# Loads of the first stage: packed constants, later matrices, and the own chunk's z products spread over six tiles

## What was changed

The 13 transfers of constants become four: one with the decay logits and the exponents, one with the two bf16 matrices, one with all other f32 constants, one with `exin`. The three small steps on the decay rates go from VectorE to GpSimd. The matrices are built by VectorE after the 11th tile of rows and by ScalarE after the 10th, and TensorE waits for them only ahead of the first state product. There are two buffers of `xnT`. The 64 products of an own chunk are issued in six pieces: 10 to 11 behind each of the second to the sixth tile after it, and the last 10 at the next own tile. ScalarE's copies of the quarters to `z` come about a tile later in its order. The last chunk's state products come after the products of `pppad`.

```diff
-    xnT = at("xnT", [128, D], BF16, 192 * K)
+
+    xnT = [at(f"xnT{i}", [128, D], BF16, (188 + 4 * i) * K) for i in range(2)]
...
-        def own_z(j, q):
-            m = 4 * j + q
-            pe.wait_ge(ac_xt, 2 * j + 2)
-            pe.wait_ge(dv_wz, DC)
-            if m >= 2:
-                pe.wait_ge(ac_z, m - 1)
-            for c in range(DC):
-                ins = pe.matmul(pz[m % 2][:, :], xnT[:, c * 128:(c + 1) * 128],
+
+        def own_z(j, first, last):
+            for i in range(first, last):
+                q, c = i // DC, i % DC
+                m = 4 * j + q
+                if i == 0:
+                    pe.wait_ge(ac_xt, 2 * j + 2)
+                    pe.wait_ge(dv_wz, DC)
+                if c == 0 and m >= 2:
+                    pe.wait_ge(ac_z, m - 1)
+                ins = pe.matmul(pz[m % 2][:, :], xnT[j % 2][:, c * 128:(c + 1) * 128],
                                 wz[:, c * D + q * 512:c * D + (q + 1) * 512],
                                 start=(c == 0), stop=(c == DC - 1))
-            ins.then_inc(pe_z, 1)
-
-        def own_state(j):
-            pe.wait_ge(ac_z, 4 * j + 4)
-            for s in range(4):
-                ins = pe.matmul(pcl[s][0:68, :], clpad[:, 64 - 4 * j:132 - 4 * j],
-                                z[j][:, s * 512:(s + 1) * 512], start=(j == 0), stop=False)
-            ins.then_inc(pe_cl, 1)
-
-        pe.wait_ge(s_const, 16 * 11)
-        pe.wait_ge(dv_set, 1)
+                if c == DC - 1:
+                    ins.then_inc(pe_z, 1)
+
+        def own_state(j, s):
+            pe.wait_ge(ac_z, 4 * j + s + 1)
+            ins = pe.matmul(pcl[s][0:68, :], clpad[:, 64 - 4 * j:132 - 4 * j],
+                            z[j][:, s * 512:(s + 1) * 512], start=(j == 0), stop=(j == TC - 1))
+            if s == 3 or j == TC - 1:
+                ins.then_inc(pe_cl, 1)
+
         for n in range(NX):
             kind, i = XTILES[n][1:]
             back = [n - a for a in OWN_AT if a <= n]
             j, d = len(back) - 1, back[-1] if back else None
             if kind == "O":
                 if j:
-                    own_state(j - 1)
+                    own_z(j - 1, 54, 64)
+                else:
+                    pe.wait_ge(s_const, 16 * 3)
                 own_transposes(j, 0)
                 continue
             if d == 1:
                 own_transposes(j, 1)
             prev_sums(n)
-            if d is not None and 2 <= d <= 5:
-                own_z(j, d - 2)
-        own_state(TC - 1)
+            if d == 1 and j:
+                if j == 1:
+                    pe.wait_ge(dv_set, 1)
+                for s in range(4):
+                    own_state(j - 1, s)
+            if d is not None and d >= 2:
+                own_z(j, 0 if d == 2 else 11 * d - 23, 11 * d - 12)
+        own_z(TC - 1, 54, 64)
...
-                ins = pe.matmul(pcl[s][0:68, :], pppad[:, c * 68:(c + 1) * 68],
-                                wz[:, c * D + s * 512:c * D + (s + 1) * 512],
-                                start=False, stop=(c == DC - 1))
-            ins.then_inc(pe_cl, 1)
+                pe.matmul(pcl[s][0:68, :], pppad[:, c * 68:(c + 1) * 68],
+                          wz[:, c * D + s * 512:c * D + (s + 1) * 512], start=False, stop=False)
+            own_state(TC - 1, s)
...
-        dv.wait_ge(s_lam, 32)
-        dv.tensor_scalar(lam_s[:, 0:5], lam_s[:, 0:5], -80.0, None, ALU.max).then_inc(dv_lam, 1)
-        dv.wait_ge(ac_lam, 1)
-        dv.tensor_scalar(lnl[:, :], lnl[:, :], 1.0, None, ALU.add).then_inc(dv_lam, 1)
-        dv.wait_ge(ac_lam, 2)
-        dv.tensor_scalar(lnl[:, :], lnl[:, :], -1.0, None, ALU.mult).then_inc(dv_lam, 1)
...
-            if n == 0:
+            if n == 1:
                 weights_of_earlier()
-            if n == 2:
+            if n == 10:
...
-            dv.wait_ge(pe_cl, TC + s + 1)
+            dv.wait_ge(pe_cl, TC + s)
...
-        ac.dma_start(out=lam_s[:, :], in_=lamin[:, :]).then_inc(s_lam, 16)
-        ac.dma_start(out=expo_s[:, :], in_=expoin[:, :]).then_inc(s_lam, 16)
-        for dst, src in ((h128_s, h128in), (i128b_s, i128bin), (i128f_s, i128fin), (td_s, tdin),
-                         (mge_s, mgein), (rend_s, rendin), (ex_s, exin), (suT, suin),
-                         (sudp_s, sudpin), (wsup_s, wsupin), (wsgT, wsgin)):
-            ac.dma_start(out=dst[:, :], in_=src[:, :]).then_inc(s_const, 16)
-
-        ac.wait_ge(dv_lam, 1)
+        ac.dma_start(out=cpa_s[:, :], in_=cpain[:, :]).then_inc(s_lam, 16)
+        ac.dma_start(out=cpc_s[:, :], in_=cpcin[:, :]).then_inc(s_const, 16)
+        ac.dma_start(out=cpb_s[:, :], in_=cpbin[:, :]).then_inc(s_const, 16)
+        ac.dma_start(out=ex_s[:, :], in_=exin[:, :]).then_inc(s_const, 16)
+
+        ac.wait_ge(gp_lam, 1)
         ac.activation(lnl[:, :], lam_s[:, 0:5], AF.Exp, scale=-1.0).then_inc(ac_lam, 1)
-        ac.wait_ge(dv_lam, 2)
+        ac.wait_ge(gp_lam, 2)
         ac.activation(lnl[:, :], lnl[:, :], AF.Ln).then_inc(ac_lam, 1)
-        ac.wait_ge(dv_lam, 3)
+        ac.wait_ge(gp_lam, 3)
...
-            if half == 0 and j:
-                ac.wait_ge(pe_z, 4 * j)
-            ac.copy(xnT[:, half * 1024:(half + 1) * 1024], pt[:, :]).then_inc(ac_xt, 1)
+            if half == 0 and j >= 2:
+                ac.wait_ge(pe_z, 4 * (j - 1))
+            ac.copy(xnT[j % 2][:, half * 1024:(half + 1) * 1024], pt[:, :]).then_inc(ac_xt, 1)
...
+            back = [n - a for a in OWN_AT if a <= n]
+            j, d = len(back) - 1, back[-1] if back else None
+            if d == 1 and j:
+                own_z(j - 1, 3)
             ac.wait_ge(dv_mv, n + 1)
             if n >= 4:
                 ac.wait_ge(pe_x, n - 3)
             ac.activation(xb[n % 4][:, :], ring[k % RING][:, :], AF.Identity,
                           bias=mv[:, 2 * n:2 * n + 1], scale=-1.0).then_inc(ac_xb, 1)
-            if n == 1:
+            if n == 9:
                 matrices()
-            back = [n - a for a in OWN_AT if a <= n]
-            j, d = len(back) - 1, back[-1] if back else None
-            if d == 1 or d == 2:
+            if d == 0 and j:
+                own_z(j - 1, 2)
+            elif d == 1 or d == 2:
                 own_turned(j, d - 1)
-            elif d is not None and d >= 3:
-                own_z(j, d - 3)
+            elif d == 4 or d == 5:
+                own_z(j, d - 4)
+        own_z(TC - 1, 2)
+        own_z(TC - 1, 3)
...
+        gp.wait_ge(s_lam, 16)
+        gp.tensor_scalar(lam_s[:, 0:5], lam_s[:, 0:5], 80.0, -80.0, ALU.min,
+                         ALU.max).then_inc(gp_lam, 1)
+        gp.wait_ge(ac_lam, 1)
+        gp.tensor_scalar(lnl[:, :], lnl[:, :], 1.0, 1.0, ALU.add, ALU.mult).then_inc(gp_lam, 1)
+        gp.wait_ge(ac_lam, 2)
+        gp.tensor_scalar(lnl[:, :], lnl[:, :], -1.0, 1.0, ALU.mult, ALU.mult).then_inc(gp_lam, 1)
```

More of the change, by code:

```diff
@@ L67, in build_nc @@
     wdn = nc.dram_tensor("wdn", [NB, 128, JC * 64], F32, kind="ExternalInput")
-    lamin = nc.dram_tensor("lamin", [128, 10], F32, kind="ExternalInput")
+    cpain = nc.dram_tensor("cpain", [128, 10 + PREV], F32, kind="ExternalInput")
+    cpbin = nc.dram_tensor("cpbin", [128, 385 + DC + 3 * JC], F32, kind="ExternalInput")
+    cpcin = nc.dram_tensor("cpcin", [128, 256], BF16, kind="ExternalInput")
+    exin = nc.dram_tensor("exin", [68, T], F32, kind="ExternalInput")
     gammain = nc.dram_tensor("gammain", [1, D], F32, kind="ExternalInput")
@@ L72, in build_nc @@
     wsdpin = nc.dram_tensor("wsdpin", [1, D], F32, kind="ExternalInput")
[L73 to L85, removed]
     yout = nc.dram_tensor("yout", [T, D], F32, kind="ExternalOutput")
@@ L132, in build_nc @@
     dv_step = sem("dv_step")
-    dv_lam = sem("dv_lam")
     dv_ew = sem("dv_ew")
@@ L167, in build_nc @@
     ac_wh = sem("ac_wh")
-    gp_set = sem("gp_set")
+    gp_lam = sem("gp_lam")
     gp_step = sem("gp_step")
@@ L175, in build_nc @@
     gp_nb = sem("gp_nb")
-    h128_s = sb("h128_s", [128, 128], BF16)
-    i128b_s = sb("i128b_s", [128, 128], BF16)
-    lam_s = sb("lam_s", [128, 10])
+    cpc_s = sb("cpc_s", [128, 256], BF16)
+    h128_s = cpc_s[:, 0:128]
+    i128b_s = cpc_s[:, 128:256]
     lnl = sb("lnl", [128, 5])
@@ L206, in build_nc @@
     z = [at(f"z{j}", [128, D], BF16, (128 + 4 * j) * K) for j in range(TC)]
-    xnT = at("xnT", [128, D], BF16, 192 * K)
+    xnT = [at(f"xnT{i}", [128, D], BF16, (188 + 4 * i) * K) for i in range(2)]
     ex_s = at("ex_s", [68, T], F32, 128 * K)
     extmp = at("extmp", [68, T], F32, 136 * K)
-    td_s = at("td_s", [128, 128], F32, 144 * K)
-    mge_s = at("mge_s", [128, 128], F32, 145 * K)
-    i128f_s = at("i128f_s", [128, 128], F32, 146 * K)
+    cpb_s = at("cpb_s", [128, 385 + DC + 3 * JC], F32, 144 * K)
+    td_s = cpb_s[:, 0:128]
+    mge_s = cpb_s[:, 128:256]
+    i128f_s = cpb_s[:, 256:384]
+    rend_s = cpb_s[:, 384:385]
+    su_s = cpb_s[:, 385:385 + DC]
+    sudp_s, wsup_s, wsg_s = [cpb_s[:, 385 + DC + i * JC:385 + DC + (i + 1) * JC] for i in range(3)]
```

(59 more changed lines are left out.)

## What the kernel has to compute

```python
x = x + attn(layernorm(x))
x = x + ffn(layernorm(x))

def attn(x):
    lam = sigmoid(lam_logit)                      # 4 decay rates
    z = einsum('btd,ed->bte', x, W)
    m = gated_scan(lam, z)                        # m_t[k] = lam[k] * m_{t-1}[k] + z_t
    h = z + einsum('btdk,k->btd', m, eta)
    return gamma * (h - mean(h)) * rsqrt(var(h) + 1e-5) + beta

def ffn(x):                                       # SCALE = 64, n = 2048, inner 8192
    x = fwht(x * SU_ug) / SCALE
    up, gate = x @ W_up.T * (Ws_up * SCALE), x @ W_gate.T * (Ws_gate * SCALE)
    x = fwht(silu(gate) * up * SU_dp) / SCALE
    return x @ W_down.T * (Ws_dp * SCALE)
```

## The kernel as it stood

| | before |
|---|---|
| time, median of 3 runs | 3872.74 us |
| lowest and highest of the 3 | 3605.13 and 3894.67 us |
| the profiled execution, time | 3580.34 us |
| its span, slowest core | 3578.1 us |
| TensorE busy over the span | 89% |
| VectorE, ScalarE busy | 38%, 28% |
| DMA over the span | 185 GB/s |

### One profiled run, no edit

How to read it: one execution, slowest core, us unless ns; L and a number is a source line. 1 busy time by engine, 2 the same in 40 slices (tenths; PEclk the granted TensorE clock), 3 DMA queues, 4 the chain that set the end, 5 groups by cost and what they waited for, 6 DMA issues and landing times.

```text
span 3578.1 us, 43498 instructions; the slowest of 8 cores (3554.5 to 3578.1 us)
## 1 busy us (share of the span) xinstructions
PE 3182.1 (89%) x16192; PEld 1464.5 (41%) x16192; DVE 1363.1 (38%) x1645; ACT 1008.2 (28%) x1169; POOL 293.7 (8%) x485
## 2 busy tenths in 40 slices
PE   0388786347999999999999999999999999999999
PEld 0144442123444444444444444444444444444444
DVE  4676674676455555555555521111110101001011
ACT  2466663455233333333333332222220000000000
POOL 0111113442000000000000000000000000000000
PEclk9988887558999999999999999999999999999999
DMA  6987873334344454444445434232328869688674
GB/s 218 324 292 277 287 283 142 118 118 153 141 171 180 163 195 168 185 168 175 185 161 203 171 112 147 100 141 89 112 65 258 238 199 267 194 246 240 181 200 123
DMA packets 353924, 661.27 MB, mean 185 GB/s; under 512 B 14964, under 2 KB 277492, under 8 KB 302068
## 3 DMA queue, kind: packets, MB, share of 16 engines
q1 hardware_dynamic: 319664, 556.83, 46.6%
q0 software_dynamic: 13824, 67.12, 4.9%
q10 hardware_dynamic: 20232, 34.55, 3.2%
HBM read 557.78 MB, written 100.66 MB: 184 GB/s over the span
## 4 chain that ended last, share of the span: by engine, by line
PE 83%; DMA 5%; ACT 4%; issue 3%; DVE 2%; POOL 2%; ACTq 0%; DVEq 0%; POOLq 0%; SPq 0%
PE bank L438 49%; PE bank L476 25%; PE pz L321 7%; DMA ring<-xfull 2%; ACT xb L750 2%; DMA xt<-xown 2%; PE bank L423 2%; POOL xt L1020 1%; DMA wsgT<-wsgin 1%; ACT xnT L734 1%; DVE bst L553 1%; ACT xh L781 1%; PE pp L297 1%; ACTq L706 0%; PE pcl L355 0%
## 5 line engine op out<-in xcount | busy, mean ns | idle before, releaser
L438 PE MATMUL bank<-uT_s,wcb 128*128 128x512 bf16 x8192 | 1817.1, 380 | 23.6 <-ACT wcb L793 16.9
L438 PEld LDWEIGHTS bank<-uT_s,wcb 128*128 128x128 bf16 x8192 | 802.3, 98 | 993.8 <-issue 32.3
L476 PE MATMUL bank<-wr,vb 128*128 128x512 bf16 x4096 | 884.2, 379 | 0.0
L654 DVE SCALAR_TENSOR_TENSOR vch<-bank,vscT,silb 128x512 bf16<-128x512 f32 x256 | 192.3, 751 | 1079.6 <-PE bank L438 1074.2
L476 PEld LDWEIGHTS bank<-wr,vb 128*128 128x128 bf16 x4096 | 400.8, 98 | 483.3
L803 ACT ACTIVATE silb<-bank,wsgT 128x512 f32<-128x512 f32 x256 | 175.9, 687 | 1035.1 <-PE bank L438 1035.0
L553 DVE BATCH_NORM_STATS2 bst<-ring 128x6 f32<-128x512 f32 x512 | 315.4, 679 | 140.7 <-DMA ring<-xfull 127.8
L691 DVE TENSOR_TENSOR ye<-bank,wsd_b 128x512 f32<-128x512 f32 x64 | 39.8, 684 | 810.0 <-PE bank L476 810.0
L750 ACT ACTIVATE xb<-ring,mv 128x2048 bf16<-128x2048 f32 x128 | 254.1, 1997 | 70.4 <-DVE mv L540 70.3
L321 PE MATMUL pz<-wz,xnT 128*128 128x512 bf16 x1024 | 266.2, 419 | 8.4 <-ACT xnT L734 8.4
L793 ACT CAST wcb<-wst 128x1024 bf16<-128x1024 f32 x256 | 265.8, 1041 | 6.1 <-DMA wst<-wug 3.4
(11 more groups left out here) (81 smaller groups left out, 1296.1 us busy)
## 6 DMA issues: line engine op xcount, KB each, us to landing
wst<-wug SPq DMA_DIRECT2D x128, 1024.0 KB, 7.0
wr<-wdh_dram SPq DMA_DIRECT2D x256, 512.0 KB, 5.7
ring<-xfull SPq DMA_DIRECT2D x112, 1024.0 KB, 6.5
win<-wdn SPq DMA_DIRECT2D x32, 2048.0 KB, 7.7
v_dram<-vch POOLq DMA_DIRECT2D x64, 512.0 KB, 4.0
wdh_dram<-who POOLq DMA_DIRECT2D x32, 1024.0 KB, 5.1
vb<-v_dram SPq DMA_DIRECT2D x32, 1024.0 KB, 9.5
ring<-wzT SPq DMA_DIRECT2D x16, 1024.0 KB, 10.7
```

The source lines that it names most:

```text
L438: ins = pe.matmul(out[:, :], wcb[w][:, c * 128:(c + 1) * 128], uT_s[:, c * T + g * 512:c * T + (g + 1) * 512], start=(c == 0), stop=(c == ...
L476: ins = pe.matmul(pd[grp % 2][t][:, :], vb[tb % 2][:, c * 512 + t * 128:c * 512 + (t + 1) * 128], wr_mov(n % 8, k), start=(c == 0), stop=( ...
L654: dv.scalar_tensor_tensor(vch[jc % 2][:, g * 512:(g + 1) * 512], pu[r][:, :], vscT[:, jc:jc + 1], silb[n % 2][:, :], ALU.mult, ALU.mult).t ...
```

## Forecast, written ahead of the run

With the start's waits and the single-xnT sequence gone, transfers at 304 GB/s were to set the pace, 24 us a chunk. Savings of 16, 25 and 9 us sum to 50, off 3872.74, giving 3823 us; range 3515 to 3865 us.

## Measured

Faster: a run takes 1.2% less time than it did.

| | before | changed |
|---|---|---|
| profiled execution, time | 3580.34 us | 3535.07 us |
| its span, slowest core | 3578.1 us | 3533.5 us |
| all timed runs | 3579.97 to 3894.67 us (4) | 3535.07 to 3554.62 us (4) |
| median of them | 3738.93 us | 3541.2 us |
| ratio of the times | | 0.9884, 95% interval 0.9843 to 0.9926 |

The kernel is faster by 1.2%. In some runs, the two longest of before and a few of the experiments among them, a part of the chip ran at a lower clock; the ratios leave such runs out, and the medians do not.

The account below looks back on a forecast made before the run.

Parts of the forecast that it names:

- The level: Whole kernel: the time before the change was taken as 3872.74 us, from which the saving was subtracted.
- The sum: Whole kernel: savings at start, own chunks and end of the first stage total 50 us; nothing later changes.
- Faster by more than 2%: Whole kernel: the outcome of a time more than 2% shorter, chance 0.15; within 2% had 0.80.
- Own chunks: First stage after W: 111 MB at 304 instead of 285 GB/s takes 365 instead of 390 us, 25 us saved.
- Start: First 60 us: 12.5 MB at 304 GB/s takes 41 us; less a few us for remaining constants, 16 us saved.
- The end: Last tile to complete sums: ten products left rather than three quarters, so TensorE lags less, about 9 us saved.
- One xnT called the limit: Own chunks before: turning, copying and four quarters run as a sequence through the single xnT; the change takes this away.
- The way to a slower kernel: Own chunks: gapped pieces keep TensorE at half clock, 9 us more per chunk, 3990 us; slower by over 2%, chance 0.05.

## Looking back

### Why the prediction was near in its sum and wrong in its level and its mechanism

The main cause of the gain is TensorE at the seam between two own chunks: fewer and shorter waits for ScalarE, and less of the work at half its clock. (An own chunk is one tile of the core's own rows with the six tiles of earlier rows behind it; the seam is where TensorE goes from the products of one to the transposes of the next.) On the slowest core a chunk's period fell from 26.02 to 23.84 us, of which idle time is 1.39 and busy time 0.79, and the stretch of own chunks fell from 409.6 to 370.1 us on the mean of the cores (408.5 to 411.1 before, 364.6 to 371.7 now). With the products in six pieces and the moved state products on the kernel before, constants and matrices as they were, the own chunks took 370.2 us; with the packed constants and the later matrices alone they took 409.0. With the state products moved and the products in four quarters they took 389.8, so the two parts of the new order give half each.

**The level was wrong.** The prediction took its saving off 3872.74 us, the median of three runs of the kernel before, and so gave 3823 us. This is the step that failed in the number. Those three runs took 3605.13, 3872.74 and 3894.67 us, and the profiled execution, from which every term of the sum was read, took 3580.34 us. A saving worked out from a trace comes off the time of that trace: 3580.34 less 50 would have been 3530, and 3535.07 was measured under the profile, 3541.2 as the median. The range of 3515 to 3865 us held the time only because it was made to span both levels.

**The sum was near, in part by luck.** 50 us were forecast, or 1.3%; the spans differ by 44.6 us, and the ratio is 0.9884, with 0.9843 to 0.9926 as its interval. Faster by more than 2% was rightly put as unlikely. But the terms missed in both directions. Forecast were 16 us for the start, 25 for the own chunks and 9 for the end; on the slowest core of each execution the start gave 9.0, the own chunks 32.7 (15 periods at 2.18) and the end 4.3, of which the state gave back 3.8.

**Own chunks: the step that failed in the mechanism.** The prediction let the transfers set the pace, 24 us a chunk, and so put TensorE's waits for ScalarE at nothing. The period came out at 23.84 us, but that the two agree is luck. The prediction took 304 GB/s, the mean of the stretch in which W comes in, for the ceiling of the transfers. That mean had a stall in it, in which VectorE builds the decay matrices: from 90 to 120 us, behind it, the kernel before ran at 338 GB/s with the DMA engines 100% busy. At 338 GB/s a chunk of 7.34 MB takes 21.7 us. With half of the products left out the own chunks did shrink, by 1.3 us each, at 329 GB/s. What sets 23.84 us is TensorE's order with its waits: 20.24 us of work, for which 20.4 had been put, and 3.60 idle, of which nearly all, 46.9 us over 14 seams or 3.35 each, is the wait for ScalarE's copy of the first half of `xnT`. The transfers are the next limit, close behind.

**Start: 16 us forecast, 3.2 measured on the mean of the cores, 8.7 on the latest, and both are known only to a few us.** Two things were missed. First, the wait of 16.42 us for the last constant is that of the slowest core. Four of the eight cores waited 16.0 to 16.9 us for it, and the other four 2.7 to 8.6 us. Packing the constants took the long waits away and had little to take on the rest; the latest core's first product of an own chunk went from 156.5 to 147.8 us. Second, the prediction let the whole shortfall of the first 60 us go, and a part of it is the time in which VectorE builds the matrices, from 50.28 to 60.14 us before, and frees no ring buffer. That time was moved, not removed: it stands from 87.92 to 99.91 us now, and the transfers fall to 222 GB/s between 90 and 120 us where they had run at 338. With the matrices put back behind the third tile the dip returned to the stretch from 30 to 60 us, at 214 GB/s, and the first product came at 146.2 us on the mean against 145.4. The traces also show an earlier begin that no term counted: ScalarE issued its 13 transfers until 19.53 us, VectorE waited for it and took its first tile at 21.91 us, and now takes it at 9.17. The first 30 us moved no more for it (256 GB/s, and 261 before).

**The end: 9 us forecast.** From the last tile in VectorE to the finished sums it was 18.8 us and is 15.9. On the slowest core the last chunk's products began 18.1 us ahead of the copy of the sums and begin 13.8 us ahead of it now, so 4.3 us are won there. The prediction counted ten products as left over; the order leaves 21 behind the last sums, where there were none, and they lengthen the state, from that copy to the first product of the attention output, from 15.3 to 19.1 us. It counted the quarters that no longer lag and not where the last of them had gone.

**One xnT called the limit.** The prediction had each chunk run as a sequence through the single `xnT`. With one `xnT` in the changed kernel the own chunks took 370.1 us, the same as with two. The products that read it stand in TensorE's order ahead of the transposes whose result overwrites it, so the buffer is free in time; the sequence is that of the two engines' orders. The kernel before has its last quarter ahead of those transposes too; that a second buffer alone would give it nothing follows from its order and was not run.

**The way to a slower kernel did not come.** It was that the pieces, with gaps between them, keep TensorE at half its clock. The reverse is seen: the granted clock from 150 to 500 us rose from 0.85 to 0.91. The later pieces of 11 products stand between sums without a wait, and ten products shorten the thin stretch at the seam. The first piece still runs at half rate in one chunk of three (4.4 us for ten products, 2.3 at the full clock).

### What to carry to other kernels

When two engines hand work to and fro at the boundary of a block, look at the boundary line by line: keep a piece of the last block's dense work for it, and put work that waits for the other engine behind work that does not. A saving in clock can come with it, and here it was a third of the gain in a period. Before a stall is called removed, see whether the work that made it is gone or only stands elsewhere; and take a ceiling from a stretch in which nothing else stalls, not from a mean. A saving read from one execution is taken off the time of that execution, never off a median of runs that do not agree.

### What the runs showed of the hardware

The cores do not start alike. In the same execution of the kernel before, the last of 13 small constants released VectorE at 37 us on three cores, at 41 us on a fourth and at 48.5 to 50.3 us on the other four, with the same program, and the first product of an own chunk came between 140.0 and 156.5 us. The late four were cores 1, 3, 5 and 7. With four packed transfers the spread was 142.4 to 147.8 us, and again one core of each pair (0 and 1, 2 and 3, 4 and 5, 6 and 7) came 3.7 to 5.0 us behind the other, though in the last pair it was core 6; no run shows why. The Trainium skill, "DMA: Bandwidth & Descriptors", section "Issuing engines are not separate DMA queues", says that transfers started by several engines share the same DMA engines, so that a second engine saves only issue time. The trace agrees: the last constant, issued on ScalarE's queue at 16.59 us, released VectorE at 50.28 us on the slowest core, in 60 us in which the transfers of SyncE's tiles took 61.2% of the DMA engines' time and the constants 6.7%.

The place of four small products changed the clock of the sixteen behind them. Moved from the front of the thin stretch at the seam into it, they cut the first quarter behind it from 5.80 to 4.17 us on the mean of 16 chunks, while they themselves went from 1.02 to 1.90 us and the granted clock from 150 to 500 us rose only from 0.85 to 0.87.
